# Two weight splits moved to earlier steps, and the unit-matrix products between the linears taken out

### What is the reference?

```python
x = x + ssd_mixer(layernorm(x), in_proj_w, conv_w, conv_b, dt_bias, A_log, D, norm_w, out_proj_w)
x = x + expert_int8(layernorm(x), fside, ctx)      # two smooth-quantized linears, silu(gate) * up between them
x = x + top_p_experts(layernorm(x), router_w, gate_w, up_w, down_w)   # 8 experts, 512 -> 1024 -> 512

# smooth-quantized linear
s = sqrt(max|x| / max|w|)            # per input column
x_q = round(x / s / x_scale);  w_q = round(w * s / w_scale)
out = x_q @ w_q.T * x_scale * w_scale.T
```

### What does the change do?

`win_split(3)` moves from the end of step 0 to step -1: on ScalarE ahead of the steps, on VectorE ahead of the mask of step -1. `win_split(4)` moves on ScalarE to step -1, between the two halves of the convolution, and on VectorE it stays in step 0, now without group 3 ahead of it. `keep_clock` and all its calls are taken out. With the bank that these products wrote now free, the PSUM banks of the linears are dealt out anew; the fourth weight transpose loses its wait for `xsi`, the transposes of x wait for an earlier clamp, and VectorE waits for each spread factor by itself.

```diff
-        SM_BANK, SR_BANK, WSC_BANK, IDLE_BANK = (0, 1, 2, 2), (3, 4, 6, 6), 7, 5
-        TURN_BANK = {"w": (0, 1, 2, 3), "x": (4, 0, 1, 2)}
-        QM_BANK = (6, 7, 3, 4)
+        SM_BANK, SR_BANK, WSC_BANK = (0, 1, 2, 5), (3, 4, 6, 6), 7
+        TURN_BANK = {"w": (0, 1, 2, 5), "x": (3, 4, 0, 1)}
+        QM_BANK = (6, 7, 2, 5)
...
# ScalarE
             nc.scalar.activation(btok[:], ps[:, 2, :].rearrange("p (t c) -> p t c", t=TT), ACT.Copy).then_inc(btd, 1)
+            win_split(3)
             act.wait_ge(ld_small, 16 * SMALL)
...
                 if c < NX:
                     conv_in(c + 2)
+                    if i == -1:
+                        win_split(4)
                     conv_out(c + 2)
-                if i == 0:
-                    win_split(3)
-                    win_split(4)
...
# VectorE
                 if n == 0:
+                    win_split(3)
                     mask(n)
                 if 0 <= n < NX:
                     state(n, 0)
                 if c < NX:
                     conv(c + 2)
                 if i == 0:
-                    win_split(3)
                     win_split(4)
...
-                    dve.wait_ge(sbp, 2 * KD * lin + (KD if k >= 2 else k + 1))
+                    dve.wait_ge(sbp, 2 * KD * lin + k + 1)
...
# TensorE
-            def keep_clock(n, bank=IDLE_BANK):
-
-                for _ in range(n):
-                    nc.tensor.matmul(ps[:, bank, :], identb[:], identb[:].unsqueeze(1).to_broadcast([P, TT, P]),
-                                     start=True, stop=True)
-
-            keep_clock(4)
...
-                    if what == "w" and t == 3:
-                        pe.wait_ge(xsi, lin + 1)
-                    if t and what == "x":
-                        pe.wait_ge(qc, PARTS * lin + t)
+                    if t >= 2 and what == "x":
+                        pe.wait_ge(qc, t - 1)
...
-                keep_clock(2 if lin else 6)
                 pe.wait_ge(wsr, lin + 1)
...
-                if lin == 0:
-                    keep_clock(6)
...
-                keep_clock(16 if lin else 4)
...
-            keep_clock(4, 2)
```

More of the change, by code:

```diff
@@ L1127, in _ @@
                 for k in range(n):
-                    dve.wait_ge(sbp, 2 * KD * lin + (KD if k >= 2 else k + 1))
+                    dve.wait_ge(sbp, 2 * KD * lin + k + 1)
                     c = slice(k * P, (k + 1) * P)
-                    ins = nc.vector.tensor_tensor(wn[:, :, c], wn[:, :, c], ps[:, SM_BANK[k], k // 3 * P:(k // 3 + 1) * P].unsqueeze(1
+                    ins = nc.vector.tensor_tensor(wn[:, :, c], wn[:, :, c], ps[:, SM_BANK[k], 0:P].unsqueeze(1
                                                                                   ).to_broadcast([P, TT, P]), ALU.mult)
@@ L1509, in _ @@
                 for k in range(n):
-                    over(ps[:, SM_BANK[k], k // 3 * P:(k // 3 + 1) * P], sm, k).then_inc(sbp, 1)
+                    over(ps[:, SM_BANK[k], 0:P], sm, k).then_inc(sbp, 1)
                 pe.wait_ge(sbr, 2 * lin + 2)
```

### What does the profiler show before the change?

How to read it: one execution, slowest core, us unless ns; L and a number is a source line. 1 busy time by engine, 2 the same in 40 slices (tenths; PEclk the granted TensorE clock), 3 DMA queues, 4 the chain that set the end, 5 groups by cost and what they waited for, 6 DMA issues and landing times.

```text
span 494.8 us, 9509 instructions; the slowest of 8 cores (489.4 to 494.8 us)
## 1 busy us (share of the span) xinstructions
PE 439.7 (89%) x3320; PEld 303.6 (61%) x3320; DVE 336.9 (68%) x512; ACT 242.6 (49%) x325; POOL 88.2 (18%) x100
## 2 busy tenths in 40 slices
PE   0798779999999956746999999999999999999997
PEld 0555547666665533322787785876858768587683
DVE  2676497888888888787287687483883847838232
ACT  1574763665673331833467365363663626636020
POOL 5336243544542003010800000000000000000000
PEclk9898996999999988797899999999999999999999
DMA  4977827445338861110477648477493773843001
GB/s 110 271 229 153 168 57 168 99 137 146 98 92 212 268 239 42 44 42 1 148 248 249 197 165 258 138 233 240 131 270 121 248 254 129 254 129 129 2 1 42
DMA packets 59775, 76.23 MB, mean 154 GB/s; under 512 B 6544, under 2 KB 43920, under 8 KB 59344
## 3 DMA queue, kind: packets, MB, share of 16 engines
q1 hardware_dynamic: 58576, 75.51, 52.2%
q10 hardware_dynamic: 1152, 0.12, 0.2%
HBM read 70.50 MB, written 0.92 MB: 144 GB/s over the span
## 4 chain that ended last, share of the span: by engine, by line
PE 67%; DVE 13%; ACT 7%; issue 7%; DMA 4%; SPq 1%; DVEq 1%; ACTq 0%
PE ps L1303 19%; PE ps L1305 19%; PE ps L1304 19%; PE ps L1456 3%; DMA spread_c<-in_upT 2%; DMA spread_c<-in_x 1%; DVE cacc L888 1%; PE ps L1440 1%; PE ps L1443 1%; PE ps L1548 1%; SPq L484 1%; PE ps L1428 1%; DVE win L862 1%; DVE win L940 1%; DVE wsc L1133 1%
## 5 line engine op out<-in xcount | busy, mean ns | idle before, releaser
L1303 PE MATMUL ps<-bT,win 128*128 128x256 bf16 x256 | 69.9, 273 | 0.0
L1304 PE MATMUL ps<-cT,win 128*128 128x256 bf16 x256 | 69.9, 273 | 0.0
L1305 PE MATMUL ps<-bT,win 128*128 128x256 bf16 x256 | 69.9, 273 | 0.0
L1304 PE MATMUL ps<-cT,worka 128*128 128x256 bf16 x256 | 69.8, 273 | 0.0
L1305 PE MATMUL ps<-bT,workb 128*128 128x256 bf16 x256 | 69.8, 273 | 0.0
L1303 PE MATMUL ps<-bT,worka 128*128 128x256 bf16 x256 | 69.8, 273 | 0.0
L1283 DVE TENSOR_TENSOR gs<-cacc,ps 128x512 f32<-128x512 f32 x32 | 21.9, 683 | 56.2 <-ACT cacc L823 55.9
L823 ACT ACTIVATE cacc<-ps 128x512 f32<-128x512 f32 x32 | 18.8, 588 | 63.6 <-PE ps L1305 63.6
L815 ACT ACTIVATE xn<-gs 128x512 bf16<-128x512 f32 x32 | 20.2, 630 | 59.0 <-DVE gs L1283 56.8
L1286 DVE TENSOR_TENSOR spread_c<-gs,xn 128x512 bf16<-128x512 f32 x32 | 22.7, 709 | 27.0 <-ACT xn L815 27.0
L1266 DVE TENSOR_TENSOR workb<-room,worka 128x1024 bf16<-128x1024 f32 x32 | 37.4, 1221 | 2.8 <-ACT worka L647 2.8
(11 more groups left out here) (274 smaller groups left out, 974.8 us busy)
## 6 DMA issues: line engine op xcount, KB each, us to landing
room<-in_downT SPq DMA_DIRECT2D x32, 512.0 KB, 4.9
room<-in_gateT SPq DMA_DIRECT2D x30, 512.0 KB, 4.8
room<-in_upT SPq DMA_DIRECT2D x30, 512.0 KB, 5.2
room<-in_winT SPq DMA_DIRECT2D x4, 1024.0 KB, 15.1
spread_c<-cums SPq DMA_DIRECT2D x16, 256.0 KB, 5.7
room<-decays SPq DMA_DIRECT2D x64, 64.0 KB, 2.5
et<-spread SPq DMA_DIRECT2D x8, 448.0 KB
wst<-in_woutT SPq DMA_DIRECT2D x8, 256.0 KB, 7.2
```

Of the source, the lines that this page charges most:

```text
L1303: nc.tensor.matmul(dst, wh, mh, start=first, stop=False)
L1304: nc.tensor.matmul(dst, wh, ml, start=False, stop=False)
L1305: return nc.tensor.matmul(dst, wl, mh, start=False, stop=last)
```

### What were the times without the change?

| | |
|---|---|
| time before, median of 2 runs | 495.42 us (494.63 to 496.21) |
| time of the profiled execution | 496.3 us |
| its span on the slowest core | 494.8 us |
| TensorE (PE) busy | 439.7 us, 89% |
| VectorE (DVE) busy | 336.9 us, 68% |
| ScalarE (ACT) busy | 242.6 us, 49% |
| share of the chain that ended last: PE, DVE, ACT | 67%, 13%, 7% |
| `keep_clock` products (L1494) | 42, from 186.2 to 238.0 us, 379 ns the median one |

### What happened to the run time?

The edit hardly moved the run time (-0.49%).

The changed kernel takes 494.31 us (median of 18 runs, 492.17 to 495.87), the kernel before 496.28 us (17 runs, 494.63 to 498.89). The ratio is 0.9951 with a 95% interval of 0.9935 to 0.9967: faster by 0.5%, or 2.4 us (1.6 to 3.2). The two medians themselves lie 2.0 us apart; gains in time are given here by the ratio, which comes with an interval. The forecast was 2.6 us. In some executions, whatever the kernel, the cores of one die take the experts' stage at a lower clock and the time is some per cent longer; times and ratios here leave these out, and of the last experiment, where all three executions were such, only what lies ahead of the experts is compared.

A forecast was written before the change was run, and what follows sets the result against it. In steps 0 and 1 TensorE, held by VectorE, was taken to bound the kernel; in the linears, VectorE and ScalarE. 495.4 - 6.2 (splits) + 3.6 (colder linears and experts) = 492.8 us, range 489 to 497.

The forecast's parts named there:

- The splits hold TensorE up in step 1 by 2.9 us, and the idle time costs 3.3 us more through the clock: Step 1: late weight splits leave TensorE idle 2.91 us before L1419; half clock behind it costs about 3.3 us.
- The moved splits find room, so nothing is lost ahead of step 1: Steps -1 and 0: VectorE's 3.17 us idle before its mask fits about one split; the other starts some 4 us earlier.
- All 6.2 us reach the end: Steps 0 and 1: TensorE runs through at full clock, and 2.9 + 3.3 = 6.2 us are saved.
- The linears lose 0.7 us in the products and 1.2 us in the small ones: Linears, cold: L1548's products cost the chain some 0.7 us, small broadcasts and transposes about 1.2 us.
- The experts start cold for about 4 us and lose 1.9 us, less 0.2 us for the unit-matrix products ahead of them: Experts' start: about 4 us cold loses about 1.9 us; dropping the last four unit-matrix products gains about 0.2 us.

The follow-up runs named there:

- the last experiment: The kernel before, unchanged, run once more for a second trace: 503.86 us (3 runs).

### Why was the prediction right, and where three of its terms were not?

The measured outcome has one main cause on each side. Moving the two weight splits takes 6.1 us out of step 1 (19.6 to 13.5 us), of which 4.1 us (2.7 to 5.6) reach the time when nothing else is changed. Taking out the unit-matrix products lets the experts begin at half clock and costs 1.7 us there (8.8 to 10.5 us), and the linears ahead of them some tenths. The kernel with both is 2.4 us faster (1.6 to 3.2).

- **The splits hold TensorE up in step 1 by 2.9 us, and the idle time costs 3.3 us more through the clock: right.** With the idle time filled by twelve unit-matrix products and the splits left late, step 1 fell by 2.9 us, and on six of eight cores the clock stayed at 1.00 where it had been 0.50; moving the splits took the other 3.2 us. The Trainium skill says in "TensorE: Matmul & The Clock Gate", section "What's actually happening", that "the default state is throttled, and activity releases the throttle"; by that rule the filled kernel had to keep its clock though it computed nothing more, and its trace agrees on those six cores (1.00 from 74 to 78 us on the slowest); on the two others, where about 1 us of waiting was left behind the products, the clock fell for 3.4 us.
- **The moved splits find room, so nothing is lost ahead of step 1: right for VectorE, wrong for TensorE, by half a microsecond.** VectorE's mask in step -1 is no later (45.41 us where it was 45.32 on the slowest core). The second split starts 2.0 us earlier on that core, where the prediction had 4. But beside the first split GpSimd's two elementwise products (L562) are slower, and TensorE waits for them. The two took 2.10 to 2.13 us together on all 24 cores of the three traces with the splits late; with the first split early they took 2.41 us where they overlapped it by 0.44 us, 2.98 us with 1.01 us of overlap and 4.30 us with 1.88. TensorE's wait there was 2.0 us in the mean over 32 cores instead of 1.3, the clock fell to half behind it on 17 of the 32 cores against 5 of the 24, and step -1 took 13.0 us instead of 12.2. Step 0 gave 0.3 us back, so 0.5 us were lost.
- **All 6.2 us reach the end: wrong, this is the step that failed.** With the splits moved alone the time fell by 4.1 us (2.7 to 5.6), and the span of the cores, in the mean over all executions, by 4.4 us. The traces hold nearly all of the missing 2 us, in means over the cores: step 1 itself gave 5.8 us and not 6.2, partly because one core in sixteen of the kernel before had not lost its clock there (16.4 us instead of 19.6); 0.5 us went in steps -1 and 0, as just said; and 0.6 us went in steps 2 to 5 (53.9 us with the splits late, 54.5 with them early). That leaves 4.7 us, and 0.3 us were not found. In steps 2 to 5 TensorE now arrives earlier than VectorE does. The PE timeline of another core of the changed kernel, in step 3, and a window of it:

```profile
93.89 0.91 PE L1419 MATMUL ps<-xs,btok 128*128 128x128 f32 x6 [0.55 <-DVE xs L976]
95.60 0.91 PE L1428 MATMUL ps<-cT,workb 128*128 128x128 f32 x6 [0.81 <-DVE workb L950]
96.44 1.10 PE L1440 MATMUL ps<-workb,xs 64*128 64x64 f32 x8
97.47 1.72 PE L1443 MATMUL ps<-workb,xs 128*128 128x64 f32 x8
```

```profile
98.00:102.00 4.00, 4.00 (x58) 3.06 (x61) 3.55 (x7) 2.95 (x4) 1.18 (x2) 0.60 0.53 169
```

  The waits of 0.55 and 0.81 us for VectorE are new, and behind them the clock fell (0.60 in the mean of that window), so L1443 takes 1.72 us where it takes 1.10 warm, and this step took 15.4 us where it took 13.4 on this core before. It hit one core here by 2 us and the others by less. The kernel with the gap filled and the splits late shows the same: 54.3 us for steps 2 to 5.
- **The linears lose 0.7 us in the products and 1.2 us in the small ones: much too large.** They lost 0.1 us against the kernel before, and 0.4 to 0.7 us against the kernel with the splits alone. The sixteen products of the first linear were to take 6.8 us all cold; they took 4.38 us for the fifteen in the trace, because the clock came back under them (0.50 from 200 to 202 us, 0.96 and 1.00 behind it), as it did before (0.50 from 206 to 208 us, then 0.84 and 1.00). And a small product that doubles delays others by little of it. The first spread products of the changed kernel, with their reader on VectorE:

```profile
184.13 2.04 PE L1493 MATMUL ps<-ident,sm 128*128 128x128 f32 x8 [3.66 <-DVE sm L1117]
185.00 2.48 DVE L1130 TENSOR_TENSOR decays<-decays,ps 128x512 f32<-128x512 f32 x4 [0.74 <-PE ps L1493]
```

  The eight took 1.13 us before and 2.04 us now, but VectorE needs only the first of them to begin, 0.87 us after they start where it was 0.56, and then has 2.48 us of work of its own. A loss of 0.91 us on TensorE is one of 0.31 us on the chain.
- **The experts start cold for about 4 us and lose 1.9 us, less 0.2 us for the unit-matrix products ahead of them: right.** The stage grew by 1.7 us, with the clock at 0.50 to 3.1 us behind its first product on the slowest core and 2.7 to 6.0 us on all. With the last twenty unit-matrix products put back it was 8.8 us again.
- **Balance.** The gain was taken 2 us too large, and the loss in the linears more than 1 us too large; the two errors have opposite signs. That 2.6 us was forecast and 2.4 us measured is therefore in part luck: the mechanisms held, the close number came from errors that cancelled.

### What carries over to other kernels?

Work of a second engine that holds TensorE up for 3 us can cost 6, since the products behind the idle time run at half clock, as they did here; so look at the granted clock behind each idle stretch, and count the doubled products with it. Products that only keep the clock are worth their place just ahead of a dense stage, and little ahead of small products whose reader has more to do than they have: here the last twenty of 42 carried most of the loss, and the kernel with the splits moved and these twenty put back measured 491.22 us against 494.31. Of what a stage gains, expect a part to come back in the next ones, where the engine that was waited for becomes the next limit. And idle time of VectorE is not free room as long as GpSimd works beside it: look at what GpSimd does there and who waits for it.

### What did the runs show of the hardware?

The clock fell after idle times of quite different length. In step 1 of the kernel before 2.91 us of idle time brought it to 0.50, and so did 1.83 us with 0.81 us behind it on another core; but 2.20 us with the same 0.81 us left it at 1.00 on a third, and in step 3 of the changed kernel waits of 0.55 and 0.81 us within 3 us were followed by a window at 0.60. Not the length of one gap alone decides. The core with 1.83 us, whose clock then stayed at half for 10 us (72.1 to 82.3 us), although TensorE was busy for all of the 8 us from 74 to 82:

```profile
70.86 0.91 PE L1419 MATMUL ps<-xs,btok 128*128 128x128 f32 x6 [1.83 <-DVE xs L976]
74.00:76.00 2.00, 2.00 (x9) 1.78 (x8) 1.90 (x3) 0.93 (x1) 1.50 (x1) 0.50 0.25 40
```

GpSimd's elementwise products are held up for about as long as VectorE's subtraction of two operands (128 x 2048, 2.28 us where it is shortest) runs beside them: 2.12 us of work took 2.41, 2.98 and 4.30 us with 0.44, 1.01 and 1.88 us of overlap. Where the overlap was 0.44 us the subtraction itself took longer, up to 3.84 us.

The experts' stage can run at the full clock on a core while all eight cores do the same dense work. A long window over it, of the kernel before:

```profile
250.00:480.00 230.00, 230.00 (x1781) 173.98 (x1779) 147.81 (x170) 114.78 (x144) 0.00 (x0) 1.00 0.57 181
```

In the second trace of the same kernel it did so only on four of the cores. The four cores of the other die have stretches of 6 to 10 us at a third level, here on core 0, while core 4 shows 1.00 in the same window:

```profile
251.00:260.00 9.00, 9.00 (x71) 7.47 (x69) 7.17 (x8) 5.39 (x9) 0.00 (x0) 0.82 0.79 233
```

The Trainium skill, "TensorE: Matmul & The Clock Gate", section "Seeing it yourself", tells of a peak-current limiter that takes a whole die to 1.95 GHz once three of its cores run dense matmuls. The second trace agrees in part: one die, 0.82 of the full clock, but in separate stretches only, with a mean of 0.96 from 250 to 480 us on core 0 and 257.9 to 258.9 us for the stage from the router's first product to the end. The first trace, and that of the changed kernel, do not agree: with eight cores busy the granted clock is 1.00, which is 2.4 GHz, for 230 us, and that stage takes 250.5 to 250.7 us on every core of both.
